# A four-layer graph network in one software pipeline: separate buffers for two layers, one pool of PSUM tiles, another layout of the score stacks, and another order of steps

**Profile.** One profiled execution on the slowest core, in us unless ns is written; L12 is line 12 of the kernel. 1 busy time (PEld: TensorE's weight loads), 2 busy tenths in 40 slices (PEclk: granted clock), 3 DMA queues, 4 the chain that ended last, 5 costly groups with the idle time before them and its releaser, 6 DMA issues.

```text
span 3608.2 us, 73867 instructions
## 1 busy us (share of the span) xinstructions
PE 3098.3 (86%) x27392; PEld 2305.6 (64%) x27392; DVE 2593.7 (72%) x5398; ACT 1637.1 (45%) x3413; POOL 664.9 (18%) x654
## 2 busy tenths in 40 slices
PE   3589998998988989898998898899898898989964
PEld 2466666666666666666666666666666666666643
DVE  4368777777767867777876877777776886777763
ACT  3234445444445444444444544444444544444442
POOL 0122112211111211211211211211211221111110
PEclk7799999999999999999999999999999999999986
DMA  5011111111110111111111111111111111111110
GB/s 175 24 31 33 44 28 33 41 44 36 37 44 21 38 44 43 30 43 26 34 44 44 32 41 34 29 40 44 35 38 34 30 40 44 38 35 44 27 29 22
DMA packets 244259, 142.15 MB, mean 39 GB/s; under 512 B 29312, under 2 KB 243840, under 8 KB 243840
## 3 DMA queue, kind: packets, MB, share of 16 engines
q1 hardware_dynamic: 243840, 136.70, 14.6%
HBM read 48.50 MB, written 12.58 MB: 17 GB/s over the span
## 4 chain that ended last, share of the span: by engine, by line
issue 56%; PE 19%; POOL 10%; DVE 7%; SPq 3%; ACT 3%; DMA 1%; DVEq 1%; POOLq 0%; ACTq 0%
PE ps L503 15%; POOL g_small L1210 3%; SPq L475 2%; POOL x L1226 2%; PE ps L530 1%; POOL v_lo L1220 1%; POOL m_all L1214 1%; PE ps L618 1%; POOL masks L1189 1%; DVE g_small L967 1%; DMA stack_q<-weights_t 1%; POOL a_small L1210 1%; ACT g_z L722 1%; DVE sc L1080 1%; POOL logits L1196 1%
## 5 line engine op out<-in xcount | busy, mean ns | idle before, releaser
L503 PE MATMUL ps<-w_hi,g_ht_hi 128*128 128x384 f16 x1536 | 502.5, 327 | 22.0 <-DVE g_z L925 21.2
L799 ACT ACTIVATE sc<-sc,neg_max 128x128 f32<-128x128 f32 x1536 | 474.9, 391 | 69.4 <-DVE neg_max L1067 66.1
L503 PE MATMUL ps<-w_lo,g_ht_hi 128*128 128x384 f16 x1536 | 501.4, 326 | 0.0
L503 PE MATMUL ps<-w_hi,g_ht_lo 128*128 128x384 f16 x1536 | 501.3, 326 | 0.0
L503 PE MATMUL ps<-a_ht_lo,w_hi 128*128 128x256 f16 x1152 | 345.3, 300 | 17.1 <-issue 17.1
L503 PE MATMUL ps<-a_ht_hi,w_hi 128*128 128x256 f16 x1152 | 347.1, 301 | 5.8 <-DVE a_ht_lo L892 4.6
L503 PE MATMUL ps<-a_ht_hi,w_lo 128*128 128x256 f16 x1152 | 344.3, 299 | 0.0
L503 PE MATMUL ps<-g_ht_hi,w_hi 128*128 128x256 f16 x1152 | 316.2, 274 | 7.7 <-DVE g_ht_lo L899 5.7
L751 ACT ACTIVATE pt_hi<-ps 128x768 f16<-128x768 f32 x256 | 206.1, 805 | 249.1 <-PE ps L674 249.1
L503 PE MATMUL ps<-g_ht_lo,w_hi 128*128 128x256 f16 x1152 | 316.1, 274 | 0.0
L503 PE MATMUL ps<-g_ht_hi,w_lo 128*128 128x256 f16 x1152 | 316.1, 274 | 0.0
(11 more groups left out here) (147 smaller groups left out, 8018.1 us busy)
## 6 DMA issues: line engine op xcount, KB each, us to landing
stack_q<-qk_hi SPq DMA_DIRECT2D x512, 48.0 KB, 2.0
stack_k<-qk_hi SPq DMA_DIRECT2D x512, 48.0 KB, 2.0
adj<-adj SPq DMA_DIRECT2D x128, 128.0 KB, 2.3
x<-x SPq DMA_DIRECT2D x32, 384.0 KB, 4.3
stack_q<-qk_lo SPq DMA_DIRECT2D x256, 48.0 KB, 2.0
stack_k<-qk_lo SPq DMA_DIRECT2D x256, 48.0 KB, 2.0
out<-x SPq DMA_DIRECT2D x32, 384.0 KB, 4.7
adjt<-adj_t SPq DMA_DIRECT2D x32, 128.0 KB, 3.1
```

Source lines behind the costliest of these rows:

```text
L503: mm = pe.matmul(tile, a(k), b(k), start=(k == 0 and n == 0), stop=(k == C - 1 and n == 2))
L799: e = act.activation(sc[:, b % 2, h, :], sc[:, b % 2, h, :], ACT.Exp, bias=neg_max[:, b, h:h + 1])
```

**Timings so far.**

| what | value |
| --- | --- |
| time, median of 3 executions | 3596.89 us (3593.73 to 3601.72) |
| the profiled execution, first to last instruction | 3608.2 us |
| TensorE matmul busy | 3098.3 us, 86% of the span, 27,392 matmuls |
| VectorE, ScalarE, GpSimd busy | 72%, 45%, 18% |
| mean granted TensorE clock | 0.943 of full speed |
| DMA, main queue | 243,840 packets, 136.70 MB, 14.6% of 16 engines |

**Task.**

```python
x = _layernorm(x + _L0_gnn_ref(x, adj, ...))   # twice: u = h m_left^T * upper + h m_right^T * lower; exp(u) * adj; ctx = att @ h_lin;
                                               # h = relu(layer_norm(ctx))
x = _layernorm(x + _L1_gnn_ref(x, adj, adj, ...))  # q, k, v; softmax(q k^T * scale + 2 adj) v; Wo
x = _layernorm(x + _L2_gnn_ref(x, adj, ...))   # twice: u = softmax(h h^T) * adj; hl, hs, hr = h W^T + b;
                                               # ctx = upper(att) hl + diag(att) hs + lower(att) hr; h = relu(layer_norm(ctx))
x = _layernorm(x + _L3_gnn_ref(x, adj, ...))   # as L1, with adj once as the bias
```

**Patch.** L0 and L2 get a set each of the buffers for transposed features, linear output, gated weights, masked exponentials and small statistics; the separate buffers `g_z`, `a_z`, `t32`, `logits` and `x4` go, and what they held is written over other buffers (`z` over `h_l`, the attention residual over `x_in`, the result over `x3`). The four PSUM tiles become one pool, with a fixed tile for every job (PLACES), released by the last reader of the job (LAST_READ); semaphores are now one per layer. A stack keeps the three blocks of a partition group side by side (`C * r:C * r + C`) where they stood four apart, and the score matmuls pick the head by that. The order WALK is new as a whole. LAG goes, and the largest number of dashes is three; the list is walked PAIRS + 3 = 35 times where it was PAIRS + 2 + 2 = 36.

```diff
-LAG = {"L0": 0, "L1": 0, "L2": 1, "L3": 2}
+PLACES = {
+    0: "L0.H1 L3.S1 L0.C1 L2.hr0 L3.S3 L3.X3 L3.T L2.hl1 L2.hs1 L0.mL0 L0.U0 L0.H0 L1.P0 L3.K",
+    1: "L0.U1 L2.S0 L2.hl0 L2.C0 L3.X2 L3.P1 L2.hr1 L3.Y L1.S1 L1.X1 L1.S2 L0.C0 L1.X3 L3.V L1.Y",
+    2: "L2.I L3.S2 L2.X0 L1.I L1.Q L2.T0 L0.I L1.S0 L0.mR0 L1.X0 L1.S3 L3.Q L1.P1 L0.mL1",
+    3: "L3.S0 L3.X0 L2.hs0 L3.X1 L3.P0 L1.K L2.S1 L2.X1 L2.C1 L1.V L3.I L1.X2 L0.T0 L1.T L0.mR1",
+}
...
 WALK = """
-    -L2:C0.norm -L2:T0 -L1:Q.lo -L2:T0.relu -L3:P1.out -L2:T0.hi -L1:K -L3:T -L1:K.hi -L2:T0.lo -L1:Q.stack_hi
...
-    L3:I.hi -L1:S3.max L0:C0 -L1:xb L3:I.lo -L3:Y.norm -L1:X2 L0:C0.ctx -L1:X2.hi -L1:S3.exp L0:C0.stats L3:Q
-    L0:C0.root L3:Q.hi -L1:X2.lo -L1:X3 L0:C0.shift L0:C0.norm L0:T0 L3:Q.lo -L1:X3.hi L0:T0.relu L0:T0.hi L3:K
...
-    L0:F.root L0:F.shift L0:F.norm L3:S3.add L2:S0.diag L2:X0.mask L2:hs0 L3:X2 L1:I L2:hr0.bias L2:C0 L3:S3.max
-    L2:hs0.out L3:X2.hi L1:I.hi L3:X2.lo L1:I.lo L3:S3.exp L2:C0.ctx L2:C0.stats L3:X3 L1:Q L3:X3.hi L1:Q.hi
-    L3:X3.lo L3:P1 L2:C0.root L2:C0.shift
...
+    --L2:C0 ---L3:X1.hi -L1:Q ---L3:X1.lo ---L3:S3.max ---L3:xb ---L3:S2.exp --L2:C0.ctx ---L3:S3.exp ---L3:P0
+    --L2:C0.stats ---L3:X2 ---L3:X3 -L1:xb L0:masks -L1:Q.hi ---L3:X2.hi ---L3:P0.out --L2:C0.root -L1:K
+    -L1:Q.stack_hi -L1:Q.lo ---L3:X3.hi --L2:C0.shift ---L3:X2.lo --L2:C0.norm --L2:T0 -L1:K.hi --L2:T0.relu
...
+    L0:H0.out -L1:S3.add L0:U0.adj -L1:S3.max --L3:I -L1:V.lo --L3:I.hi --L3:I.lo -L1:S2.exp L0:C0 L0:C0.ctx
+    -L1:S3.exp -L1:P0 L0:C0.stats --L3:Q -L1:X3 -L1:X2 L0:C0.root --L3:Q.hi -L1:P0.out -L1:X3.hi L0:C0.shift
+    -L1:X2.hi -L1:X3.lo --L3:K --L3:Q.stack_hi L0:C0.norm --L3:K.hi --L3:K.stack_hi -L1:X2.lo L0:T0 --L3:Q.lo
...
-LOOP_START = 3 + MOST_BACK + (PAIRS - 3 - MOST_BACK) % LOOP_TURNS
-TURNS = PAIRS + 2 + MOST_BACK
+LOOP_START = 1 + MOST_BACK + (PAIRS - 1 - MOST_BACK) % LOOP_TURNS
+TURNS = PAIRS + MOST_BACK
...
-        m_all = sb("m_all", [P, 4 * C * T], F16)
...
+        def gnn_tiles(kind):
+
+            tiles = {n: sb(f"{kind}_{n}", shape, dt) for n, shape, dt in (
+                ("ht_hi", [P, C, T], F16), ("ht_lo", [P, C, T], F16), ("h_l", [P, 2, D + 1], F32),
+                ("gated", [P, 2, 2, P], F32), ("exp_adj", [P, 2, P], F32), ("small", [P, 64], F32))}
...
+            return {**tiles, "z": tiles["h_l"][:, :, 0:D]}
...
-        gnn = Slots(sem("gnn_full"), [sem("gnn_evac0"), sem("gnn_evac1")], psum[0:2], ("L0", "L2"))
-        att = Slots(sem("att_full"), [sem("att_evac0"), sem("att_evac1")], psum[2:4], ("L1", "L3"))
-        slots = {"L0": gnn, "L2": gnn, "L1": att, "L3": att}
+        ps = Tiles(sem("ps_full"), {"V": sem("ps_read_vector"), "S": sem("ps_read_scalar")}, psum)
...
-                            sp.dma_start(stack[n][32 * third:32 * third + 32, r:HEADS:4, :],
-                                         src[32 * r:32 * r + 32, :, :]).then_inc(a_stacked.sem, 16)
+                            sp.dma_start(stack[n][32 * third:32 * third + 32, C * r:C * r + C, :],
+                                         src[32 * r:32 * r + 32, :, :]).then_inc(a_stacked[kind].sem, 16)
...
+            def tile_free(kind, job, turn, *sources):
+
+
+                before = ps.user_before(kind, job, turn)
+                jobs = [before] * (before is not None) + [(kind, source, turn) for source in sources]
+                for e in "VS":
+                    counts = [ps.read_by[e].until(k, j, t) for k, j, t in jobs
+                              if LAST_READ[k][j][0] == e]
+                    if counts:
+                        pe.wait_ge(ps.read_by[e].sem, ps.read_by[e].value(max(counts), turn))
...
                         head = HB * (b % 2) + h
+                        head = C * (head % 4) + head // 4
```

More of the change, by code:

```diff
@@ L108 @@
 MOST_BACK = max(back for _, back, _ in ORDER)
+WHERE = {(kind, step): (n, back) for n, (kind, back, step) in enumerate(ORDER)}
 LOOP_TURNS = 2
-LOOP_START = 3 + MOST_BACK + (PAIRS - 3 - MOST_BACK) % LOOP_TURNS
-TURNS = PAIRS + 2 + MOST_BACK
+LOOP_START = 1 + MOST_BACK + (PAIRS - 1 - MOST_BACK) % LOOP_TURNS
+TURNS = PAIRS + MOST_BACK
 class Turn:
@@ L120, in __init__, with before, index, last_before @@
         self.k, self.reg = k, reg
-    def before(self):
-        return Turn(self.k - 1, self.reg)
+    def before(self, n=1):
+        return Turn(self.k - n, self.reg)
     def from_on(self, k):
         return self.reg is not None or self.k >= k
-    def index(self, lag):
-        return self.k - lag if self.reg is None else self.reg + (self.k - lag)
+    def index(self):
+        return self.k if self.reg is None else self.reg + self.k
+def last_before(kind, step, turn, job):
+    n, back = WHERE[(kind, step)]
+    found = []
+    for other in ("L1", "L3"):
+        m, other_back = WHERE[(other, job)]
+        pairs_ago = other_back - back + (m > n)
+        found.append((-(pairs_ago + back - other_back), m, other, pairs_ago))
+    _, _, other, pairs_ago = max(found)
+    return other, turn.before(pairs_ago)
+def first_of(kind, *steps):
+    return min(steps, key=lambda step: WHERE[(kind, step)][::-1])
+def last_of(kind, *steps):
+    return max(steps, key=lambda step: WHERE[(kind, step)][::-1])
 class Counter:
     def __init__(self, events):
[L141 to L145, removed]
+        self.places = [(kind, event, WHERE[(kind, step)][0], WHERE[(kind, step)][1], amount)
+                       for kind, listed in events.items() for event, step, amount in listed]
     def per_turn(self):
@@ L150, in until, with value @@
     def until(self, kind, event, turn):
-        place, late = [(p, lt) for k, e, p, lt, _ in self.places if (k, e) == (kind, event)][0]
-        walked = turn.k + late - LAG[kind]
+        place, back = [(p, b) for k, e, p, b, _ in self.places if (k, e) == (kind, event)][0]
         total = 0
-        for _, _, other, other_late, amount in self.places:
-            pairs = walked - other_late + (other <= place)
+        for _, _, other, other_back, amount in self.places:
+            pairs = turn.k + back - other_back + (other <= place)
             total += amount * (pairs if turn.reg is not None else min(max(pairs, 0), PAIRS))
         return total
+    def value(self, count, turn):
+        return count if turn.reg is None else turn.reg * self.per_turn() + count
 class Signal(Counter):
@@ L166, in __init__ @@
         self.sem = sem
[L168 to L212, removed]
@@ new lines, in at, with __init__, tile, reader @@
+    def at(self, kind, event, turn):
+        return self.value(self.until(kind, event, turn), turn)
+class Tiles:
+    def __init__(self, full, read_by, tensors):
+        self.tensors = tensors
+        self.full = Signal(full, {kind: [(job, job, 1) for job in JOBS[kind]] for kind in JOBS})
+        self.read_by = {e: Signal(read_by[e], {kind: [(job, last[2:], 1) for job, last in LAST_READ[kind].items()
+                                                     if last[0] == e] for kind in JOBS}) for e in "VS"}
+        self.users = {n: sorted((WHERE[(k, j)][0], WHERE[(k, j)][1], k, j) for (k, j), p in PLACE.items() if p == n)
+                      for n in PLACES}
+    def tile(self, kind, job):
+        return self.tensors[PLACE[(kind, job)]]
+    def reader(self, kind, job):
+        return self.read_by[LAST_READ[kind][job][0]].sem
+    def user_before(self, kind, job, turn):
+        users = self.users[PLACE[(kind, job)]]
+        n = [(k, j) for _, _, k, j in users].index((kind, job))
+        for m in range(n - 1, n - 1 - (MOST_BACK + 2) * len(users), -1):
+            _, back, other, other_job = users[m % len(users)]
+            pair = turn.before(back - users[n][1] - m // len(users))
+            if turn.reg is not None or 0 <= pair.k < PAIRS:
+                return other, other_job, pair
+        return None
@@ L302, in features_of @@
             return tile[:, 0:C * T].rearrange("p (c t) -> p c t", c=C)
+            return f"{job}.{part}" if part else job
         def heads_of(tile):
@@ new lines, in graph_stack_kernel @@
+        g_lo = of_each(g_kinds, "lo", {"x": "T0.lo"})
+        g_resid = of_each(g_kinds, "resid", {"x": "F.res"})
+        a_kinds = ("L1", "L3")
+        a_hi = of_each(a_kinds, "hi", parts("hi", "I", "Q", "K", "V", "X0", "X1", "X2", "X3", "T"))
+        a_stacked = {kind: Signal(sem(f"{kind}_stacked"), {kind: [(step, step, 16 * (8 if "hi" in step else 4)) for step in (
+            "Q.stack_hi", "Q.stack_lo", "K.stack_hi", "K.stack_lo")]}) for kind in a_kinds}
+        a_vlo = of_each(a_kinds, "vlo", {"x": "V.lo"})
@@ new lines, in graph_stack_kernel, with last_scores @@
+        a_max = of_each(a_kinds, "max", {b: f"S{b}.max" for b in "0123"})
+        a_exp = of_each(a_kinds, "exp", {b: f"S{b}.exp" for b in "0123"})
+        a_xb = of_each(a_kinds, "xb", {"x": "xb"})
+        a_var = of_each(a_kinds, "var", {"x": "Y.stats"})
+        a_root = of_each(a_kinds, "root", {"x": "Y.root"})
```

(139 more changed lines are left out.)

433 lines of the change are left out of this document (209 added, 224 removed), and 8 rows, old and new, of the table LAST_READ.

**Estimate beforehand.** The prediction took TensorE to bound the steady part, so that only idle time could go: 3597 - 138 (steady idle) - 20 (ends) + 15 (new waits) = 3454 us. It gave 3455 us, 8 times in 10 between 3360 and 3580.

**Effect.** The kernel now needs 4.2% less time.

3446.01 us median (3438.88 to 3446.46) against 3595.31 us (3588.23 to 3601.72) for the kernel before in the same runs: 0.9576 of the time, with a 95% interval of 0.9554 to 0.9598. The profiled execution went from 3608.2 to 3444.6 us, 163.6 us less; the medians are 149.3 us apart, as the profiled execution of the kernel before took longer than its timed ones.

The account below looks back on a forecast made before the run.

Parts of the forecast that it names:

- 138 us less idle in the steady part: TensorE between the ends: 43 us per 1000 less idle, from T0's and I's waits, about 138 us over 3200 us.
- 20 us less at the ends: Ends of the run, with 100.7 and 79.1 us idle: one walk of 36 goes, taken as 20 us.
- 15 us of new waits: Transposes I with fewer jobs ahead, and all layers sharing four tiles: new waits put at 15 us.
- TensorE's busy time unchanged: TensorE: same matmuls of the same shapes, so its work stays and only idle time can go.
- T0's waits: Transpose T0 waiting for normalised rows, 38.6 us per 1000, about 2.3 us each: nearly all counted as gone.
- The added jobs: Between C0 and T0: X2 and K more for L2, P0 and K for L0; 3.7 and 7.1 us.
- the sharing of four PSUM tiles: All layers share four tiles: named as one source of the 15 us of new waits.
- waits of I: Transpose I waiting for the layer before, 15.7 us per 1000 in the steady part: a third counted as gone.
- the short waits of P: Steady part, TensorE's short waits for pt_lo: claimed to stay.
- The stack copies: Copies into the stacks, 27.8 us in five waits, mostly at the ends: their way moves little in the middle.

**Why the prediction was right, and which terms were off.**

The prediction gave 3455 us, by 138 us less idle in the steady part, 20 us less at the ends, and 15 us of new waits, with TensorE's busy time unchanged. The measured time is 3446.01 us. The direction and the main mechanism were right. Idle time fell by 117.4 us, not by 143, and busy time by 46.2 us, not by nothing; these two nearly cancelled, so that the number came within 9 us is luck.

- **The main cause: T0's waits went, because more work stands ahead of it.** T0 is the transpose of the normalised rows of C0, a product on TensorE. The prediction held that five TensorE jobs between C0 and T0 instead of three outlast the normalisation on the other engines. T0 waited 136.4 us in 61 waits over the run before, and 14.3 us in three waits after. With one of the added jobs, K (2.95 us), put behind T0 again, the kernel took 3703.44 us, 7.4% more than after the change, and T0 waited 158.4 us. That shows K's place ahead of T0 to be decisive.
- **The margin was thin, and in L0 it was helped.** The added jobs were put at 7.1 us in L0 and 3.7 in L2, by the mean time of a matmul; they are 3.5 and 3.3 us. After the change T0's rows are ready 0.66 and 0.74 us before TensorE reaches it. In the kernel before, 48 of T0's 136.4 us were a step of L0's normalisation on VectorE that took 1.75 us for two elements beside an addition of GpSimd; in the new order the addition runs elsewhere, and the step takes 0.15 us. By estimate L0's T0 would otherwise still wait 0.9 us a turn. The prediction did not see this, so that "nearly all" of T0's waits went is in part luck. No run moved that addition alone: how much of the gain is its part stays open.
- **The order needs its tiles.** The prediction counted the sharing of four PSUM tiles as a small cost and not as a condition. With the new order on three tiles in turn the kernel took 4082.56 us (1.138 of before). On the kernel before, moving one T0 behind K, and a V between it and the next job, halved T0's waits, but gave 250 us of new waits for tiles, and 3872.91 us. A hand-made order on the old tiles may be better than that one; none other was tried, and the new order was not run on two pairs of tiles.
- **"The work of TensorE stays, so only idle time can go" was wrong.** Busy time fell by 46.2 us with the same matmuls. A stop of 2.56 us in the kernel before was followed by work at a granted clock of 0.51, and matmuls ran at that lower level for 269.3 us in sum before and 231.3 after: 19 of the 46.2 us. The other 27 us are open; stretches without a matmul fell from 467 to 238. With K put behind T0 again the same matmuls took 91.7 us more, 86.7 of them by the clock: a third of that loss of 253.6 us.
- **The new waits, put at 15 us, were the worst-sized term: one of them alone is 132.5 us.** X1, a transpose of L3, waits 4.4 us a turn until VectorE has read hs0, a product of L2 whose PSUM tile X1 takes over. VectorE is late because two operations on two elements take 1.75 and 1.72 us while GpSimd adds. With one of the two additions made to run where VectorE reads PSUM, and the other moved ahead, the kernel took 3359.27 us (0.9365 of before), and these operations 0.16 us. So the two holds had taken back about 2.2% of the time, counted net of a new one: the moved addition held another small operation of VectorE, to 1.45 us from 0.17. The Trainium skill states the mechanism ("SBUF — State Buffer", section "Who interferes with whom"): an operation of VectorE with two inputs in SBUF contends with one of GpSimd that reads SBUF, and the one that comes second blocks. The trace agrees: 1.75 us against 0.16 for the same kind of operation, ending with GpSimd's.
- **Smaller terms.** All waits of I, the transpose that begins a layer, for the layer before went in the steady part (15.7 us per 1000, counted as a third), and so did the short waits of P, a product of the attention layers, for its operand pt_lo (8.9, counted as staying); a wait of I for a tile came (7.9). The wait of L1's I in the kernel before, 1.46 us, also came behind an operation of VectorE that took 1.43 us for two elements beside an addition of GpSimd, so part of it, too, may be that hold and not the order. The ends gave 16.8 us, forecast as 20.
- **The stack copies have no part in it**, as forecast: with the old layout, and 244,253 packets instead of 145,949, the kernel took 3442.08 us.
- **Not shown:** what the separate buffers of L0 and L2 are worth by themselves. Shared buffers under the new order would need other waits to be free of races, and that was not tried.

**What to carry to other kernels.**

Where engines walk one list in order, count the work that stands between a result's start and its use, and check for every job which PSUM tile it takes over and who reads that last: an order and its number of tiles can only be judged together. Price a stop of TensorE at its length and, where the trace shows a lower clock behind it, at the slow work too. When GpSimd's steps are moved, look at which operations of VectorE on SBUF alone then run beside them, and at which they ran beside before: an order can gain or lose by that alone.

**What the runs showed of the hardware.**

Operations of VectorE with both operands in SBUF were held until an addition of GpSimd that had begun first was over: 0.16 became 1.75 us for two elements, and 0.96 became 2.45 us for a 128x768 tile. One operation on a single SBUF operand was held as well, two elements times a constant: 0.17 became 1.45 us. Beside such additions, operations on a 128x768 tile that read one operand from PSUM kept their 0.95 us, and a reduction of one SBUF operand its 0.94 us. After stops of TensorE of 2.56 and 4.46 us, the granted clock was 0.51 and 0.50 in the stretch of work behind them. That was so after 33 of 43 T0 waits of over 2 us in the kernel before, and after all 30 waits of over 4 us in the kernel after. With that long stop shortened to 1.3 us a turn, matmuls ran for 166.1 us at the lower level where they had run for 231.3, and the mean clock was 0.961.
